# Two more probability tiles per odd group turned by DMA in the first graph layer, with weight splits and a constant moved

**Profile.** The page is one execution under the profiler, slowest core; times in us unless marked ns, Lnnn a source line. Parts: engine busy times, 40 slices in busy tenths (PEclk is TensorE's granted clock), DMA queues, the critical chain, the costliest instruction groups (busy, mean ns, idle before and its releaser), DMA issues.

```text
span 563.2 us, 11656 instructions; the slowest of 8 cores (557.8 to 563.2 us)
## 1 busy us (share of the span) xinstructions
PE 517.0 (92%) x4378; PEld 350.2 (62%) x4378; DVE 469.1 (83%) x886; ACT 425.1 (75%) x734; POOL 301.9 (54%) x213
## 2 busy tenths in 40 slices
PE   7968999899998898989999999988999899999994
PEld 4635666566667785665666676645766566666662
DVE  4698999979768997798989999586248999899977
ACT  4587899978726446699999998585437999999970
POOL 5154368387863504998584813748033466574421
PEclk9997999989998999999999999999999999999998
DMA  6694996757514231617041231610018473544431
GB/s 197 180 201 103 206 169 104 152 108 191 93 79 140 81 144 39 181 46 148 2 81 71 58 96 37 126 44 2 1 56 195 87 150 76 134 74 68 77 65 74
DMA packets 102774, 58.24 MB, mean 103 GB/s; under 512 B 86688, under 2 KB 93600, under 8 KB 102592
## 3 DMA queue, kind: packets, MB, share of 16 engines
q1 hardware_dynamic: 102656, 57.48, 44.6%
q0 software_dynamic: 64, 0.03, 0.0%
HBM read 25.97 MB, written 1.05 MB: 48 GB/s over the span
## 4 chain that ended last, share of the span: by engine, by line
PE 57%; DVE 19%; ACT 10%; issue 6%; DMA 4%; SPq 2%; POOL 1%; DVEq 0%; POOLq 0%; ACTq 0%
PE bank_tr L966 17%; PE bank_sc L529 11%; PE bank_o L1042 9%; PE bank_sc L957 8%; DVE probs L1429 7%; PE bank_o L973 5%; ACT probs L1288 4%; DMA pt<-w_o_both 3%; PE bank_sc L1171 2%; DVE pt L631 2%; PE bank_tr L1081 2%; DVE pt L1486 2%; ACT pt L1252 2%; DVE pt L640 1%; DVE probs L1688 1%
## 5 line engine op out<-in xcount | busy, mean ns | idle before, releaser
L1288 ACT ACTIVATE probs<-probs,low_units 128x1024 f32<-128x1024 f32 x168 | 192.5, 1146 | 18.7 <-DVE low_units L1429 16.1
L1429 DVE CUSTOM_DVE_ANT_0 probs<-bank_sc,ring_adj 128x1024 f32<-128x1024 f32 x168 | 203.1, 1216 | 0.6 <-PE bank_sc L957 0.2
L966 PE MATMUL bank_tr<-ident,probs 128*128 128x128 f32 x1248 | 171.5, 279 | 16.5 <-ACT pt L1252 5.2
L966 PEld LDWEIGHTS bank_tr<-ident,probs 128*128 128x128 f32 x1248 | 142.1, 142 | 61.8 <-issue 22.0
L1486 DVE COPY pt<-bank_tr 128x512 f32<-128x512 f32 x152 | 104.5, 688 | 22.4 <-PE bank_tr L966 20.0
L957 PE MATMUL bank_sc<-k_cat,q_cat 96*128 96x512 f16 (+1 forms) x384 | 112.9, 383 | 7.8 <-DVE low_units L1429 7.0
L1252 ACT ACTIVATE pt<-bank_tr 128x512 f32<-128x512 f32 x168 | 97.5, 587 | 19.1 <-PE bank_tr L966 18.4
L1042 PE MATMUL bank_o<-pt,v_sb 128*32 128x256 f32 x1216 | 101.3, 387 | 0.0
L973 PE MATMUL bank_o<-pt,v_parts 128*32 128x256 f16 x480 | 65.5, 276 | 4.5 <-DMA pt<-w_o_both 2.8
L973 PEld LDWEIGHTS bank_o<-pt,v_parts 128*32 128x32 f16 x480 | 41.0, 96 | 34.9 <-issue 28.3
L957 PEld LDWEIGHTS bank_sc<-k_cat,q_cat 96*128 96x128 f16 (+1 forms) x384 | 34.4, 98 | 28.4 <-DVE low_units L1429 13.4
(11 more groups left out here) (139 smaller groups left out, 829.5 us busy)
## 6 DMA issues: line engine op xcount, KB each, us to landing
ring_adj<-in_adj SPq DMA_DIRECT2D x32, 512.0 KB, 4.8
q_cat<-pt SPq DMA_DIRECT2D x30, 128.0 KB, 2.7
staged<-in_w_late SPq DMA_DIRECT2D x15, 256.0 KB, 4.6
k_cat<-pt SPq DMA_DIRECT2D x18, 128.0 KB, 2.3
k_cat<-pt SPq DMA_DIRECT2D x9, 256.0 KB, 3.9
x_sb<-in_x_rows SPq DMA_DIRECT2D x1, 1024.0 KB, 7.7
rows<-in_rows SPq DMA_DIRECT2D x1, 896.0 KB, 7.0
pt<-in_w_first SPq DMA_DIRECT2D x3, 256.0 KB, 6.7
```

The lines of the kernel that those rows point to most:

```text
L966: last = pe.transpose(bank_tr[:, turn.bank((*key, i)), q * P:(q + 1) * P], src[:, (4 * i + q) * P:(4 * i + q + 1) * P], ident[:, :])
L1288: act.activation(probs_slot(a, s), probs_slot(a, s), ACT.Exp, scale=-1.0, bias=lift_slot(s) if by_dma(a, s) else low_slot(s), accum_out=su ...
L1429: dve.tensor_tensor_reduce(probs_slot(a, u), bank_sc[:, 2 * (u % 2):2 * (u % 2) + 2, :], ring_adj[:, tile % 4, :], -1.0, BIG, ALU.add, ALU ...
```

**Old kernel.**

| what | before |
|---|---|
| time, median of 2 runs | 563.39 us |
| time of the profiled execution | 565.26 us |
| span on its slowest core | 563.2 us |
| PE / DVE / ACT / POOL busy | 517.0 / 469.1 / 425.1 / 301.9 us |
| first scores of the first layer, last output of it | 24.3 us, about 160.6 us |
| transposing DMAs, 25 to 160 us | 32; landing after 3.0 / 3.5 / 8.9 us (min / median / max) |
| DMA engines' busy share, 25 to 155 us | 72.5% |
| GpSimd, one unit split in two parts | 1.04 + 2.15 us |

**Task.**

```python
Q = (x @ W_q + b_q).reshape(B, N, H, hd)      # 8 heads of 32
K = (x @ W_k + b_k).reshape(B, N, H, hd)
V = (x @ W_v + b_v).reshape(B, N, H, hd)
scores = jnp.einsum('bihd,bjhd->bhij', Q, K) / jnp.sqrt(jnp.float32(hd))
a, c = x @ w_g[:D], x @ w_g[D:]
soul_bias = a[:, :, None] + c[:, None, :] + b_g
scores = scores + (soul_bias + jnp.log(adjacency + EPS))[:, None, :, :]
attn = jax.nn.softmax(scores, axis=-1)
out = jnp.einsum('bhij,bjhd->bihd', attn, V).reshape(B, N, D)
return out + x
```

**Modification.** In the odd groups of the first layer two heads of four (units with u % 8 in 0, 2, 4, 6) go through GpSimd and the transposing DMA, where one did before: 24 units and 48 transposes, where it was 16 and 32. GpSimd's staging for that layer alternates between two buffers. The V of one more head is split. The splits of three of the four "down" weight chunks move out of the first layer to between the mask tiles of the second, and the others are spread over its even groups. The key constant (k_offset, a VectorE product with a sum) is made before the first layer's attention and no longer at step 9, and the product behind the second layer's key weights moves from step 15 to 13. The two rows of biases that make soul_bias are computed one behind the other, and all four copies of them are issued by GpSimd's queue.

```diff
 def by_dma(a, u):
 
-    return u % 4 == 0 and (a != 1 or u // 8 % 2 == 1)
+    odd = u // 8 % 2 == 1
+    return (u % 4 == 0 and (a != 1 or odd)) or (a == 0 and odd and u % 4 == 2)
...
-    return u // 4 % 2, u // 8 % 2
+    return u // 2 % 4, u // 8 % 2
+
+
+def slot_of(a, u):
+
+    if not by_dma(a, u):
+        return u % 4
+    return {0: 0, 4: 4, 2: 5, 6: 6}[u % 8]
+
+
+def before_in_slot(a, u):
+
+    return max((v for v in range(u) if slot_of(a, v) == slot_of(a, u)), default=None)
...
+FIRST_PIECES = {0: ("V", 2), 1: ("V", 3), 7: ("Q", 0), 11: ("Q", 1), 13: ("kw", 0)}
...
+        if layer == 0 and i == 1:
+            for h in range(2):
+                ring.add(("soul", h), "lo", split=True)
...
-LATE = ([("fc", 0)] + [("up", i) for i in range(4)] + [("down", i) for i in range(4)] + [("qkv1", i) for i in range(3)]
-        + [("qkv2", i) for i in range(3)])
+LATE = ([("fc", 0)] + [("up", i) for i in range(4)] + [("down", 0)] + [("qkv1", i) for i in range(3)]
+        + [("down", i) for i in range(1, 4)] + [("qkv2", i) for i in range(3)])
...
+    split_first = [split_p[0], w_qkv[0][:, 1:3].rearrange("p i s c n -> p (i s c n)").rearrange("p (s n) -> p s n", s=2)]
+    first_slots = rows[:, 1:9, :].rearrange("p r d -> p (r d)").rearrange("p (i n) -> p i n", i=2)
+    v_sixth = col_row[:, HALF:HALF + NT * HD].bitcast(F16).rearrange("p (s m x) -> p s m x", s=2, m=NT)
...
+    def staged_parts(a, u):
+
+        if a:
+            return [split_p[a][:, part] for part in range(2)]
+        return [split_first[(DMA_NTH[a, u] - 1) % 2][:, part] for part in range(2)]
...
+            pool.dma_start(q_cat[ROWS + 2 + part:ROWS + 3 + part, :, :], soul[P // 2:P // 2 + H, part, :]
+                           ).then_inc(soul_in, 16)
...
-            LATE_BEHIND = {4: (0,), 8: (1, 2), 12: (3, 4), 20: (5,), 28: (6, 7), 36: (8,), 44: (9, 10), 52: (11,)}
-            for u in range(0, UNITS, 4):
-                sp_turn_unit(sp, 0, u)
...
+                if q == 1:
+                    sp_load_late(sp, 10)
+                    sp_load_late(sp, 11)
...
-                before = [v for b, v in DMA_UNITS[:nth - 1] if b == a][-1:]
+                nth, whole, (hi, lo) = DMA_NTH[a, u], probs_slot(a, u), staged_parts(a, u)
+
+                earlier = [v for b, v in DMA_UNITS[:nth - 1] if b == a]
+                before = earlier[-1:] if a else earlier[-2:-1]
                 pool.wait_ge(a_exp, exps_before[a] + u + 1)
+                if earlier:
+                    pool.wait_ge(p_split, nth - 1)
+                if (a, u) == (0, 4):
+                    pool.wait_ge(pe_turn, turn.filled((0, "V", V_PIECES - 1)))
                 for v in before:
                     n, b = dma_home(v)
                     pool.wait_ge(turned_in[0][n][b], dma_count(a, v))
...
+                if a == 0:
+                    sixth = v_sb[:, :, 6 * HD:7 * HD]
+                    pool.tensor_scalar(v_sixth[:, 0], sixth, 1.0, 0.0, ALU.mult, ALU.add).then_inc(p_v, 1)
+                    pool.wait_ge(p_v, at + 3)
+                    pool.tensor_tensor(v_sixth[:, 1], sixth, v_sixth[:, 0], ALU.subtract).then_inc(p_v, 1)
...
-            LATE_SPLIT = {2: (0,), 4: (1,), 6: (2, 3), 8: (4,), 10: (5, 6), 12: (7,), 14: (8,)}
-            for n in range(2 * GROUPS):
-                split_unit(0, 4 * n)
-                if n == 0:
+            LATE_SPLIT = {4: (0,), 5: (1,), 8: (2,), 9: (3,), 12: (4,), 13: (5,)}
+            for u in range(0, UNITS, 2):
+                if by_dma(0, u):
+                    split_unit(0, u)
+                if u == 0:
                     split_v(0)
-                split_late(LATE_SPLIT.get(n, ()))
-                if n % 2 and n >= 5:
-                    group = (n - 5) // 2
+                if u % 4 == 0:
+                    split_late(LATE_SPLIT.get(u // 4, ()))
+                if u >= 20 and u % 8 == 4:
+                    group = (u - 20) // 8
                     residual(group)
                     if group == 4:
                         bias(NT)
-            split_late(range(LATE_ENDS["down"], LATE_ENDS["qkv1"]))
+            split_late(range(6, 9))
             residual(6)
             residual(7)
             for i in range(NT + 1, 2 * NT):
                 bias(i)
+                if i >= 2 * NT - 3:
+                    split_late((i - 2 * NT + 12,))
...
+            def weigh_parts(a, group, m, term):
 
                 v_part, p_part = TERMS[term]
-                return pe.matmul(bank_o[0:HD, :], v_parts[:, v_part, m, group % 2, :],
-                                 pt_parts[:, group % 2, :, p_part, m, :].rearrange("p (n j) q -> p n j q", n=2)[:, :, 0, :],
-                                 start=(m == 0 and term == 0), stop=(m == NT - 1 and term == 2), skip_group_check=True)
+                for j in range(HG):
+                    if by_dma(a, 8 * group + j):
+                        last = pe.matmul(bank_o[32 * j:32 * j + 32, :], v_of_head(HG * (group % 2) + j)[:, v_part, m, :],
+                                         pt_parts[:, group % 2, :, p_part, m, :].rearrange("p (n j) q -> p n j q", n=2
+                                                                                           )[:, :, j, :],
+                                         start=(m == 0 and term == 0), stop=(m == NT - 1 and term == 2),
+                                         skip_group_check=True)
+                return last
...
-            layer0_qk((2,))
+            pe.wait_ge(first_lo, 6)
             soul_product(1)
-            layer0_qk((3, 4, 5))
+            layer0_qk((2, 3, 4, 5))
...
+                pe.wait_ge(late_split, LATE_ENDS["down"])
...
+                dve.wait_ge(rows_in, 16)
...
+            k_offset()
             split_soul(0)
-            dve_split_qk(dve, dense, 0, (2,))
             split_soul(1)
-            dve_split_qk(dve, dense, 0, (3, 4, 5))
-
-            attention(0, {6: spread_kw, 9: k_offset,
+            dve_split_qk(dve, dense, 0, range(2, FIRST_QK))
+
+            attention(0, {6: spread_kw,
```

More of the change, by code:

```diff
@@ L190, in projections @@
         ring.add((layer, "qk", i), "lo", split=True)
-        if layer == 0 and i in (1, 2):
-            ring.add(("soul", i - 1), "lo", split=True)
+        if layer == 0 and i == 1:
+            for h in range(2):
+                ring.add(("soul", h), "lo", split=True)
 def dense_ring():
@@ L252 @@
 CHUNK = DC * D
-LATE = ([("fc", 0)] + [("up", i) for i in range(4)] + [("down", i) for i in range(4)] + [("qkv1", i) for i in range(3)]
-        + [("qkv2", i) for i in range(3)])
+LATE = ([("fc", 0)] + [("up", i) for i in range(4)] + [("down", 0)] + [("qkv1", i) for i in range(3)]
+        + [("down", i) for i in range(1, 4)] + [("qkv2", i) for i in range(3)])
+LATE_AT = {"fc": 0, "up": 1, "down": 5, "qkv1": 9, "qkv2": 12}
 LATE_SLOTS = 4
@@ L332, in graph_layers @@
     var_eps, rstd = small[:, 224:232], small[:, 232:240]
-    low_units = sb("low_units", [P, 8])
+    low_units = sb("low_units", [P, 12])
     v_parts = sb("v_parts", [P, 2, NT, 2, HD], F16)
@@ L353, in graph_layers @@
     first_hi, first_lo, v_lo_w = sem("first_hi"), sem("first_lo"), sem("v_lo_w")
-    p_ones, soul_in, soul_q_in, a_q_hi = sem("p_ones"), sem("soul_in"), sem("soul_q_in"), sem("a_q_hi")
+    p_ones, soul_in, a_q_hi = sem("p_ones"), sem("soul_in"), sem("a_q_hi")
     id_zero, id_ready, consts = sem("id_zero"), sem("id_ready"), sem("consts")
@@ L363, in graph_layers @@
     v_lift, p_hi, p_split, p_v = sem("v_lift"), sem("p_hi"), sem("p_split"), sem("p_v")
-    turned_in = [[[sem(f"turned_in{part}{n}{b}") for b in range(2)] for n in range(2)] for part in range(2)]
+    turned_in = [[[sem(f"turned_in{part}{n}{b}") for b in range(2)] for n in range(4)] for part in range(2)]
     y_out = sem("y_out")
@@ L381, in graph_layers @@
     pvs_before = [0, GROUPS + NT, 2 * GROUPS + NT]
+    V_SPLIT_BEFORE = [0, 4, 6, 8]
     def unit(u):
@@ L393, in probs_slot, with low_slot, lift_slot, v_of_head @@
     def probs_slot(a, u):
-        if u % 8 == 4:
+        slot = slot_of(a, u)
+        if slot < PROBS:
+            return probs[:, slot, :]
+        if slot == PROBS:
             return qkv_bytes[:, 0:N] if a == 0 else spare[:, :]
-        return probs[:, u % PROBS, :]
-    def low_slot(u):
-        at = u % PROBS if u % 8 != 4 else PROBS
-        return low_units[:, at:at + 1]
[L404 to L411, removed]
+        return first_slots[:, slot - PROBS - 1, :]
+    def low_slot(a, u):
+        return low_units[:, slot_of(a, u):slot_of(a, u) + 1]
+    def lift_slot(u):
+        at = 8 + u // 2 % 4
+        return low_units[:, at:at + 1]
+    def staged_parts(a, u):
+        if a:
+            return [split_p[a][:, part] for part in range(2)]
+        return [split_first[(DMA_NTH[a, u] - 1) % 2][:, part] for part in range(2)]
+    def v_of_head(h):
+        if h == 6:
+            return v_sixth
+        return v_parts[:, :, :, h // HG, :]
     def first_turned(a, u):
@@ L423, in sp_turn_unit @@
```

(54 more changed lines are left out.)

10 lines of the change are left out of this document (3 added, 7 removed).

**After the run.** Slower: a run takes 6.0% more time than it did.

The changed kernel takes 597.35 us (median of 11 runs, 594.41 to 600.57) against 563.77 us before (median of 10). The ratio is 1.0605, with a 95% interval of 1.0575 to 1.0635: it is 33.6 us slower, where I had forecast 558.0 us.

The account below looks back on a forecast made before the run. It took TensorE and VectorE as both nearly full in the first layer's attention, with VectorE's relief deciding. The terms -4.3 - 1 - 2 + 2 summed to -5.3 us, giving 558.0 us, between 552.0 and 564.0 us.

Parts of the forecast that it names:

- the new waits: First layer's odd groups: waiting for the last unit's transposes, 0.5 us for each of four groups, 2 us in all.
- The room: Odd group's last unit in the first layer: some 9 us from its exponential to its product.
- The way: Odd group's last unit through GpSimd and transposing DMA: 3.2 us of split and 3.5 to 8.9 us of landing.
- The strongest way to a slower kernel: Last unit's transposes land late, four odd groups wait 3 us each: 568 us; slower by over 2% had chance 0.04.
- the 4.3 us: First layer, VectorE: eight units each lose a 0.69 us eviction and get a 0.15 us addition, saving 4.3 us.
- making the second layer's key constant before the attention: VectorE: 1.71 us leaves a nearly full stretch but partly delays the bias rows at the beginning; 1 us net gain.
- GpSimd's second staging buffer: First layer: GpSimd's next split need not wait for a late transpose landing, as at 107.63 us; 2 us gain.
- the moved weight splits fall where GpSimd has room: GpSimd: the moved weight splits fall where it has room; no time was counted for them.

**Why the prediction was wrong.**

**The main cause.** The first layer's attention works on 64 units of 128 x 1024 probabilities, eight to a group. Some units go to GpSimd, which splits each in two passes into a high and a low float16 part, and then to transposing DMAs; the change sends four units of each odd group this way where it was two, and the last of them comes later in the group than before. The kernel became 33.6 us slower because in each of the four odd groups TensorE stands still until the transposes of this last unit land, 32.9 us in all (13.7, 5.3, 4.9 and 9.0 us), where the kernel before had 2.8 us of such waits. They are late mainly because they stand on the sync queue behind bulk loads. With the transposes and the splits unchanged and only the loads issued behind each odd group's last transpose, the kernel took 572.07 us in place of 597.35 us, and the waits fell to 9.6 us. Without the eight added units, with all else of the change kept, it took 563.78 us. So the added units cost all of the loss, and three quarters of it (25.3 of 33.6 us) hangs on the order of the queue. Of the 8.3 us that are left, 4.3 us went when GpSimd's second pass for the added units was mostly left out too.

**The step that failed.** I had counted the new waits at 0.5 us for each odd group, 2 us in all; they measured 32.9 us, 8.2 us a group. That the last unit's way through GpSimd and the DMA stands against a room in time was the right mechanism; two sizes in it were off.
- The room. I gave a last unit 9 us from its exponential to its product. In the second odd group the exponential is done at 99.6 us and TensorE is ready at 106.7 us: 7.1 us. In the last odd group it is done at 167.9 us and TensorE, which has no further scores of the layer to make, is ready at 171.7 us: 3.8 us. There the room is shorter than the 6.7 us that I counted for the way at its best, and this group waits even with the loads moved, for 4.3 us.
- The way, in the second odd group. I took 3.2 us of split and 3.5 us or somewhat more of landing. Measured were 1.5 us until GpSimd came to it, 3.3 us of split, 1.1 us until the second transpose was issued and 6.2 us to its landing, 12.1 us. That is 5.0 us more than the room, and the trace shows a wait of 5.3 us. I had seen that the last unit stands behind two adjacency tiles, and one landing of 8.9 us behind such loads, and still counted with about the median landing of 3.5 us; the landing that belongs to a place in the queue is the one seen behind the same loads.

**What I had not seen.** In the first odd group, units 8 to 15, six late pieces of the queries, x (1 MB) and two weight chunks are issued behind unit 8, and so now ahead of unit 10. Unit 10's transposes took 3.7 us each to issue and landed after 8.7 and 7.3 us, and unit 14's split, which uses the same staging buffer, had to wait for that until 64.65 us, with its second pass until 66.91 us. With this block alone moved behind the group's last unit the first wait went from 13.7 to 4.0 us and the time to 588.11 us. With only the loads moved that stand between the third and the last such unit of each odd group (two adjacency tiles and a weight chunk), it went to 575.56 us.

**The slower side.** The strongest way to a slower kernel that I named, that the last unit's transposes land late in each odd group, is what happened. I priced it at 3 us a group and 568 us, and gave a slower kernel a chance of 0.04. By my own numbers the way was 3.2 us and 3.5 to 8.9 us, so 6.7 to 12.1 us, against a room of 9 us; with the loads ahead in the queue the upper end was the likely one.

**The gain.** VectorE's copies fell by 8, as counted, but the waits outweigh what that saves. With the loads moved and most of GpSimd's added second pass left out the kernel still took 567.80 us, 4.0 us over the one without the added units, with 7.3 us of waits for transposes. No run shows a gain from the added units. That the 4.3 us were there and only covered by the waits is an estimate: over the six kernels with added units (48 cores, 6.4 to 34.7 us of waits for transposes) the start of the first layer's last output rises by 1.14 us with each us of waiting, and the straight line comes to 148.4 us at no waiting, 5.2 us sooner than the mean of 153.6 us without the added units. It reaches beyond what was measured. GpSimd was not the limit in the kernel as changed: with its second pass cut for the added units the time was 595.28 us and the waits 34.3 us. It counts only once the loads are out of the way, by some 4 us.

**The side terms.** I counted 1 us for making the second layer's key constant before the attention and 2 us for GpSimd's second staging buffer. With only these side changes the first layer's last output started 2.2 us sooner on the slowest core and 3.1 us sooner on the mean of the eight, so the two terms fit as a sum; no run parts them. But the whole kernel took 563.78 us, a ratio of 1.0012 (0.9997 to 1.0027): what is gained in the first layer does not reach the end. The rest of the kernel took 2.1 us longer on the slowest core and 1.6 us on the mean. Why stays open. I had said that the moved weight splits fall where GpSimd has room, and the trace doesn't speak against it: GpSimd stands idle for 7.7 us behind them.

**The queue.** The changed kernel's trace shows that a transpose issued right behind loads lands after 6.2 to 8.7 us where one issued alone lands after 3.1 to 3.3 us, and moving the loads behind it gave 25.3 us back. The Trainium skill, page "DMA: Bandwidth & Descriptors", section "Queues, rings and completion order", says that on each DMA engine the descriptors are consumed in ring order; the runs here agree, with 25.3 us for a change of order alone.

**What to carry to other kernels.**

When more work goes through a DMA queue, don't price the new transfers by their median landing: write down the queue's order, find the last transfer that a consumer waits for, and add up what stands ahead of it, for each place in the order, against the time from its producer to its consumer. Bulk loads that nobody needs soon belong behind the small transfers that somebody waits for; but see whom they then stand ahead of. Look at the last group by itself: where the consumer has no other work left, the room is shortest. A move of work to an engine with room doesn't pay if the new way is longer than the room in time that its consumer leaves.

**What the runs showed of the hardware.**

- A transpose of 128 x 1024 float16 takes SP 1.22 us to issue when nothing stands ahead, and the issue itself takes longer right behind loads: 3.7 us each for the two behind the six pieces of the queries, x and two weight chunks. Where the same block, a third chunk and two adjacency tiles had been moved ahead of unit 16 it took 5.3 us, and the transpose landed after 11.0 us.
- A wait costs more than its length. By the line over 48 cores above, an estimate, the first layer's end moves by 1.14 us with each us of waiting. After the changed kernel's second wait TensorE's granted clock is 0.50, its lower level of 1.2 GHz, and eight 128 x 128 transposes take 1.91 us at 114.34 us where they took 1.04 us at 104.79 us. Busy time in stretches of 2 us of the changed kernel around that wait:

```profile
core 3: us, PE busy (x) PEld busy (x) DVE busy (x) ACT busy (x) POOL busy (x), PEclk, DMA share, GB/s
...
104.00:106.00 2.00, 1.81 (x12) 1.05 (x10) 2.00 (x6) 2.00 (x5) 1.70 (x3) 1.00 0.96 306
106.00:108.00 2.00, 0.60 (x2) 0.11 (x2) 1.97 (x7) 2.00 (x7) 2.00 (x2) 1.00 1.28 328
108.00:110.00 2.00, 0.00 (x0) 0.00 (x0) 1.24 (x3) 1.16 (x3) 1.65 (x2) 1.00 1.25 74
110.00:112.00 2.00, 0.00 (x0) 0.03 (x1) 0.00 (x0) 0.00 (x0) 0.94 (x1) 0.55 1.24 273
112.00:114.00 2.00, 2.00 (x21) 1.11 (x22) 0.00 (x0) 0.00 (x0) 1.85 (x2) 0.50 1.05 203
```

TensorE is idle from 106.7 to 112.0 us, the clock (third column from the right) falls to 0.55 on average from 110 to 112 us, and the first products behind the wait run at 0.50. TensorE is then busy throughout, and the clock is 0.74 on average from 116 to 118 us and 1.00 from 118 us on. The Trainium skill, page "TensorE: Matmul & The Clock Gate", Part 1, section "What's actually happening", says that the throttled state is the default and that activity releases it; this trace agrees, with 0.50 behind the idle time and 1.00 after the busy one.
- Two heads of the float16 products with V, which write different groups of 32 partitions of the output, start together in the changed kernel (at 89.39 and 89.40 us, 0.28 us each). A piece of two tiles with two such heads goes from 89.39 to 90.39 us before the next transposes start; with one such head it took from 72.34 to 73.34 us before. In this pair of pieces the second head's float16 products took no time of their own.
